# Cross attentions on eight cores: head pairs in groups of 1, 2, 2, 2, 1 in place of 2, 2, 2, 2

## The chip, the cores and the metric

The kernel runs on all eight cores of one Trainium2 chip. Each core computes one element of the batch and exchanges nothing with the others, so all run the same instructions on other data. The metric is the time of one execution in microseconds on the device, taken by the slowest core.

## What is computed

Four layers act in turn on x, which is 56 tokens of 128 features for each batch element, with a context of 1500 rows of 128 features and a condition vector: L0 (a cross attention), L1 (the refine stage), and L2 and L3 (each a self attention, a cross attention and an MLP). The cross attentions of L0, L2 and L3 are what the change is about. Cut from the reference, that of L2:

```python
q_c = _ln(x) @ W_qc + b_qc
kv_c = _ln(context) @ W_kvc + b_kvc
k_c, v_c = jnp.split(kv_c, 2, axis=-1)
# 16 heads of 8 features each
c_attn_w = jax.nn.softmax(jnp.einsum('bhqd,bhkd->bhqk', q_c, k_c) * scale, axis=-1)
c_attn_out = jnp.einsum('bhqk,bhkd->bhqd', c_attn_w, v_c)
x = x + c_attn_out @ W_cproj + b_cproj
```

L1, the refine stage, attends to the same context and then mixes three experts; several of its weight products do not depend on x and are folded into one another beforehand. These folds are qk (key and query weights), fa and fb (value weights into the first expert layer), and wa and wb (the second expert layer into the output weights).

## The kernel before

Every engine has its own list of instructions, written out by hand in order: the blocks `sync`, `gpsimd`, `tensor`, `scalar` and `vector` at the end of the program call the parts of each stage. Engines meet only at counting semaphores (`then_inc`, `wait_ge`), so an engine that waits holds everything behind it in its own list. Functions with a `beside` argument call back at named places, so that work of another stage can be set between the steps of this one.

The 16 heads are 8 pairs, and a pair's 2 x 56 queries make 112 columns (QB). The 1500 keys are 12 chunks of 125. The bank C and the three behind it hold scores, RINGS and the next are a ring of two banks, MIX and OUT are one bank each. A cross attention (class `Cross`) goes through these steps:

- Maxima. `tensor_max` (L667) multiplies a pair's queries with a third of the keys (500 columns) into one of the two ring banks, and `vector_max` (L674) takes the maximum along it. There are 24 such maxima a stage. A maximum's product waits until the one two before it has been read.
- Shift. When the maxima of a group of pairs are there, VectorE negates them and splits them into two bf16 parts (L680, L686, L689), TensorE turns them (`tensor_turn_max`, L697), and ScalarE writes them into two rows of the stacked queries (`scalar_shift`, L703). From then on a product of keys and queries gives the score less its maximum.
- Scores and exponentials. A block is four chunks for the two pairs of a group: eight products in two halves (`tensor_scores`, L717), then one exponential of 896 columns on ScalarE (`scalar_probs`, L727). A group has three blocks, a stage twelve.
- Sums. `tensor_sums` (L743) multiplies the exponentials with the values, to which a column of ones is added, eight products a block into OUT.
- Keep and turn. ScalarE copies the sums of the first three groups between two exponentials and those of the last group at the end (`scalar_keep`, L753). TensorE turns them per group (`tensor_turn`, L762), VectorE takes the reciprocals of the denominators (L772) and scales (L776), TensorE transposes (L827), and the output projection follows (L830).

`Cross.tensor` sets TensorE's order: a maximum ahead of each half block, the sums of a block behind the scores of a later one. In its first stretch, up to place m7, it waits mostly for VectorE; the warming products `keep_warm` (L263), which compute nothing that is used, or value columns of the next chunk (L484) stand there. In L0 the folds wa and wb (L904) stand at the places m1, m2 and m3, and qk, fa and fb (L897, L900) ahead of the stage.

## Time and profile before

| | us |
|---|---|
| median of the three runs shown | 192.06 (189.71 to 194.22) |
| the profiled execution | 192.68 |
| its span on core 0, the slowest | 190.5 |
| spans of its eight cores | 181.7 to 190.5 |
| mean granted TensorE clock, core 0 and core 6 (span 181.7) | 0.919 and 0.991 of full |
| busy on core 0: TensorE, VectorE, ScalarE, GpSimd | 172.6, 112.7, 68.9, 32.1 |

The busy time of TensorE says little alone, since warming products and pipelined ends are in it. The sections behind this one work with instructions in order of time. All times count from the first instruction of the span of the core named. A line such as L667 is the line of the program before; in the changed program the same statement stands some lines further down.

### The profile page before, as it was taken

What the parts mean: (1) busy time and instruction counts of PE and PEld (TensorE: products, weight loads), DVE (VectorE), ACT (ScalarE), POOL (GpSimd) and SP (SyncE); (2) the same over time, 40 slices, a digit from 0 to 9 for tenths busy, and PEclk for the clock granted to TensorE, in tenths of its full rate; (3) what the DMA queues carried; (4) which work ended last, traced back from release to release, by engine and by line L of the source; (5) the groups of instructions that cost most, each with busy time, mean ns of one, the idle gap of its engine ahead of it and who ended that gap; (6) DMA issues with size and microseconds to landing.
All of it is one profiled execution on the core that took longest, in us unless ns stands there. A gap on an engine that the chain in (4) does not pass through costs nothing.

```text
span 190.5 us, 4073 instructions; the slowest of 8 cores (181.7 to 190.5 us)
## 1 busy us (share of the span) xinstructions
PE 172.6 (91%) x1665; PEld 107.8 (57%) x1677; DVE 112.7 (59%) x308; ACT 68.9 (36%) x120; POOL 32.1 (17%) x50
## 2 busy tenths in 40 slices
PE   7698997999899999889899998999869889988995
PEld 2344673766764668645464665657426546656553
DVE  5779649895153434682579992146784599950311
ACT  3275542666601404013113668221211215666010
POOL 7265780000012020330100000012341000000100
PEclk9999998799997999855999999999988999999756
DMA  5995469992000006950000000000289100000000
GB/s 118 278 316 195 104 158 210 308 297 86 3 0 0 0 3 149 219 117 2 3 0 0 3 3 0 3 0 0 58 184 215 30 0 3 2 3 3 0 0 6
DMA packets 4681, 14.68 MB, mean 77 GB/s; under 512 B 834, under 2 KB 1074, under 8 KB 4275
## 3 DMA queue, kind: packets, MB, share of 16 engines
q1 hardware_dynamic: 4228, 13.87, 28.0%
q10 hardware_dynamic: 436, 0.56, 1.2%
q8 instruction: 13, 0.21, 0.5%
q14 instruction: 4, 0.03, 0.0%
HBM read 7.49 MB, written 0.03 MB: 39 GB/s over the span
## 4 chain that ended last, share of the span: by engine, by line
PE 63%; DVE 23%; ACT 4%; DMA 3%; issue 3%; POOL 1%; SPq 0%; DVEq 0%; ACTq 0%; POOLq 0%
DVE max_sb L674 9%; PE ps L263 8%; PE ps L667 8%; PE ps L743 8%; PE ps L717 6%; DMA nat_sb<-ctx_nat 3%; PE ps L475 3%; PE ps L484 3%; PE ps L622 2%; ACT prob_sb L727 2%; PE ps L762 2%; PE ps L1273 2%; PE ps L1265 2%; PE ps L983 1%; DVE bias_row L385 1%
## 5 line engine op out<-in xcount | busy, mean ns | idle before, releaser
L674 DVE TENSOR_REDUCE max_sb<-ps 112x1 f32<-112x500 f32 x72 | 44.8, 672 | 7.2 <-PE ps L667 6.8
L727 ACT ACTIVATE prob_sb<-ps 125x896 f32<-125x896 f32 x36 | 32.6, 912 | 11.6 <-PE ps L717 11.5
L667 PE MATMUL ps<-kstack,qstack 98*112 98x500 bf16 x72 | 29.5, 412 | 2.2 <-DVE max_sb L674 1.8
L263 PE MATMUL ps<-const_sb 128*128 128x512 bf16 x77 | 27.8, 442 | 0.6 <-issue 0.5
L717 PEld LDWEIGHTS ps<-qstack,kstack 98*128 98x128 bf16 x288 | 20.6, 104 | 7.6 <-issue 2.5
L717 PE MATMUL ps<-qstack,kstack 98*128 98x112 bf16 x288 | 24.9, 217 | 0.1
L415 POOL TENSOR_TENSOR ln_rstd<-ln_ve,minus_half 56x1 f32<-56x1 f32 x8 | 4.4, 544 | 107.6 <-DVE ln_ve L408 107.6
L743 PE MATMUL ps<-prob_sb,val_sb 125*32 125x112 f32 x576 | 21.3, 267 | 0.9 <-ACT prob_sb L727 0.5
L667 PEld LDWEIGHTS ps<-kstack,qstack 98*112 98x112 bf16 x72 | 9.4, 131 | 11.6 <-issue 5.8
L743 PEld LDWEIGHTS ps<-prob_sb,val_sb 125*32 125x32 f32 x576 | 13.3, 110 | 3.5 <-issue 1.3
L553 POOL TENSOR_TENSOR part_sb<-rest_sb,part_sb 128x500 bf16<-128x500 f32 x9 | 10.2, 1133 | 26.7 <-DVE part_sb L548 26.6
L263 PEld LDWEIGHTS ps<-const_sb 128*128 128x128 bf16 x89 | 9.4, 116 | 8.3 <-issue 5.3
L523 ACT ACTIVATE part_sb<-ps,col_sb 128x500 bf16<-128x500 f32 x9 | 6.1, 677 | 16.2 <-PE ps L475 16.1
L772 DVE RECIPROCAL o_rate<-ps 56x16 f32<-56x16 f32 x3 | 0.7, 249 | 16.6 <-PE ps L762 16.6
L532 ACT COPY val_sb<-ps 125x512 f32<-125x512 f32 x9 | 5.3, 586 | 13.0 <-PE ps L484 13.0
L703 ACT CAST qstack<-ps 2x224 bf16<-2x224 f32 x12 | 4.0, 334 | 11.3 <-PE ps L697 11.3
L484 PE MATMUL ps<-w_sb,ctxN_sb 128*125 128x128 f32 x48 | 7.1, 283 | 0.0
L484 PEld LDWEIGHTS ps<-w_sb,ctxN_sb 128*125 128x125 f32 x48 | 6.2, 187 | 1.3 <-issue 1.0
L475 PE MATMUL ps<-ctxN_sb,w_sb 128*128 128x500 f32 (+1 forms) x14 | 6.8, 564 | 0.2
L622 PE MATMUL ps<-qpart,select 128*98 128x112 bf16 x72 | 5.3, 217 | 1.7 <-DVE qpart L632 0.9
L541 DVE SCALAR_TENSOR_TENSOR rest_sb<-ps,col_sb,part_sb 128x500 f32<-128x500 f32 x9 | 6.6, 729 | 0.0
L1399 PE MATMUL ps<-zeros 128*128 128x512 bf16 x17 | 5.5, 493 | 1.2 <-DVE zeros L1583 1.2
(226 smaller groups left out, 246.8 us busy)
## 6 DMA issues: line engine op xcount, KB each, us to landing
kstack<-part_sb SPq DMA_DIRECT2D x12, 375.0 KB, 5.6
w_sb<-weights SPq DMA_DIRECT2D x1, 1475.0 KB, 14.9
w_sb<-weights SPq DMA_DIRECT2D x1, 1408.0 KB, 12.3
w_sb<-weights SPq DMA_DIRECT2D x1, 1153.5 KB, 11.2
kstack<-part_sb SPq DMA_DIRECT2D x12, 93.8 KB, 2.2
kstack<-part_sb SPq DMA_DIRECT2D x6, 187.5 KB, 3.4
w_sb<-weights SPq DMA_DIRECT2D x1, 896.0 KB, 8.7
nat_sb<-ctx_nat SPq DMA_DIRECT2D x3, 256.0 KB, 6.6
```

The costliest lines, as they stand in the source:

```text
L263: pe.matmul(ps[:, bank, :], busy[:, 0:D], busy[:, 0:512], start=True, stop=True)
L475: ins = pe.matmul(fill_ps(f"{self.layer}.K{j}")[:, lo:hi], w(self.wkv, 0, D), self.context()[:, j * KB + lo:j * KB + hi], start=True, stop ...
L484: ins = pe.matmul(to[0:CK, c * D:(c + 1) * D], self.context()[:, chunk * CK:(chunk + 1) * CK], w(self.wkv, D, D), start=True, stop=True)
L523: self.s["act"].done(act.activation(part_sb[:, 0, cols], src, ACT.Identity, bias=self.bias()), f"hi{j}")
L541: self.s["dve"].done(dve.scalar_tensor_tensor(rest_sb[:, cols], fill_ps(f"{self.layer}.K{j}")[:, 0:KB], self.bias(), part_sb[:, 0, cols], ...
L553: s.done(pool.tensor_tensor(part_sb[:, 2, cols], rest_sb[:, cols], part_sb[:, 1, cols], ALU.subtract), f"lo{j}")
L622: last = pe.matmul(ps[0:ROWS, bank, at:at + QB], select[:, part, p, :], qpart[:, part, :, :].rearrange("f e q -> f (e q)"), start=(part == ...
L667: pe.matmul(ps[0:QB, RINGS + i % 2, 0:KB], self.queries(p), kstack[:, self.u, p, j * KB:(j + 1) * KB], start=True, stop=True).then_inc(max ...
L674: dve.tensor_reduce(max_sb[:, p, j:j + 1], ps[0:QB, RINGS + i % 2, 0:KB], AX.X, ALU.max).then_inc(max_kept, 1)
L717: last = pe.matmul(ps[:, C + 2 * (n % 2) + c // 2, at:at + QB], kstack[:, self.u, p, k0:k0 + D], self.queries(p), start=True, stop=True)
L727: act.activation(prob_sb[0:CK, n % 3, :, :].rearrange("p (a c) k -> p a (c k)", a=2), ps[0:CK, C + 2 * (n % 2):C + 2 * (n % 2) + 2, 0:2 * ...
L743: last = pe.matmul(ps[32 * quarter:32 * quarter + 2 * VW, OUT, g * QB:(g + 1) * QB], val_sb[:, self.u, b * CB + c, 2 * p:2 * p + 2, :].rea ...
```

## The change

Pairs go through a stage in five groups of 1, 2, 2, 2 and 1 pairs. The groups of one pair have two blocks of six chunks (six products and an exponential of 672 columns), those of two keep three blocks of four, so a stage has thirteen blocks. The maxima are taken pair by pair. TensorE sends one maximum ahead of each half block, and two more ahead of the first group's last sums; the sums always stand behind the scores of the next block, but for the first group. VectorE takes the maxima without a break, and then copies the sums of the first four groups in one piece (`vector_keep`, 448 columns); the last group's sums are kept by ScalarE. The last group uses the columns of the first one's sums, so its sums wait for that copy. Two warming products stand at a new place named wait, ahead of the turn of group 1's maxima, and one behind that of group 0; those at m5, m6 and m7 are gone. The copy of the last third of the values stands behind ScalarE's first shift in L2 and L3. In L0 the folds qk and fa stand behind the first maximum, fb behind the second, wa between the last sums and the last turn, wb ahead of the lead products of the refine stage; ScalarE's copies of wa and wb follow the stage.

Cut to its core:

```diff
-G = PAIRS // GROUP
-BLOCKS = 3
-CB = NC // BLOCKS
+GROUPS = [(0, 1), (1, 3), (3, 5), (5, 7), (7, 8)]
+G = len(GROUPS)
+CB = 4
+CB_ALONE = 6
...
-    L2_cross_norm=5, L2_max_m0=1, L2_max_m5=1, L2_max_m6=1, L2_max_m7=1, L2_mlp=4, L2_mlp_norm=1, L2_mlp_turned=1, L2_own_norm=0,
+    L2_cross_norm=5, L2_max_m0=1, L2_max_mt=1, L2_max_wait=2, L2_mlp=4, L2_mlp_norm=1, L2_mlp_turned=1, L2_own_norm=0,
...
-CONSTS = [("ident", 128), ("head", 8), ("parity", 2), ("own", 2 * D), ("fold", LQ), ("heads", 64)]
+CONSTS = [("ident", 128), ("head", 8), ("parity", 2), ("own", 2 * D), ("fold", LQ), ("heads", 64), ("alone", 2 * VW)]
...
+            @staticmethod
+            def summed(g, rows=slice(0, D)):
+                return ps[rows, OUT, g % (G - 1) * QB:(g % (G - 1) + 1) * QB]
...
+                if (g, c0) == (G - 1, 0):
+                    pe.wait_ge(o_kept, self.at + 1)
...
-            def scalar_keep(self, act, g0, g1):
-                act.wait_ge(sums_made, (self.first + g1) * BLOCKS)
-                act.copy(o_sb[:, g0:g1, :].rearrange("p g q -> p (g q)"), ps[:, OUT, g0 * QB:g1 * QB]).then_inc(o_kept, 1)
+            def vector_keep(self, dve):
+                dve.wait_ge(sums_made, self.at * N_BLOCKS + BLOCKS.index((G - 1, 0, CB_ALONE)))
+                dve.tensor_copy(o_sb[:, 0:G - 1, :].rearrange("p g q -> p (g q)"), ps[:, OUT, 0:(G - 1) * QB]).then_inc(o_kept, 1)
+
+            def scalar_keep_last(self, act):
+                act.wait_ge(sums_made, (self.at + 1) * N_BLOCKS)
+                act.copy(o_sb[:, G - 1, :], self.summed(G - 1)).then_inc(o_kept_last, 1)
...
+                for b in range(N_BLOCKS):
+                    g, c0, _ = BLOCKS[b]
+                    last = b + 1 < N_BLOCKS and BLOCKS[b + 1][0] > g
                     for half in range(2):
-                        more(m + half)
-                        self.tensor_scores(pe, g, b, half)
...
+                        more(sent + 1)
+                        self.tensor_scores(pe, b, half)
+                    if g and last:
                         self.tensor_turn_max(pe, g + 1)
...
+                    beside(f"n{b}")
+                    if not g and last:
+                        self.tensor_sums(pe, b - 1)
+                        more(MAX_OF[1] + 2)
+                        self.tensor_sums(pe, b)
+                        beside("wait")
+                        self.tensor_turn_max(pe, 1)
+                    elif (g, c0) > (1, 0):
+                        self.tensor_sums(pe, b - 1)
+                for g in range(2):
+                    self.tensor_turn(pe, g)
+                self.tensor_sums(pe, N_BLOCKS - 1)
+                for g in range(2, G - 1):
+                    self.tensor_turn(pe, g)
                 beside("kept")
...
-                if at == "m1":
-                    refine.lead["act"].wait(pe, "anchor")
-                    refine.tensor_folds(pe, ("wa",), slice(0, 2))
-                elif at == "m2":
-                    refine.tensor_folds(pe, ("wa",), slice(2, 4))
-                elif at == "m3":
-                    refine.fold["act"].wait(pe, "qk")
+                if at == "m0":
+                    refine.tensor_folds(pe, ("qk", "fa"))
+                elif at == "m1":
+                    refine.tensor_folds(pe, ("fb",))
+                elif at == "mt":
+                    refine.fold["act"].wait(pe, "fb")
...
+                elif at == "kept":
+                    pe.wait_ge(probs_made, N_BLOCKS)
+                    refine.tensor_folds(pe, ("wa",))
+                elif at == "scaled":
                     refine.tensor_folds(pe, ("wb",))
```

Where the instructions stand. First TensorE's list at the opening of L0's cross attention, in the program before. L897 and L900 are the folds qk, fa and fb, L667 a maximum's product, L904 the folds wa and wb, L697 the turn of the maxima, L717 scores:

```order
L897 MATMUL ps<-w_sb 128x128
L900 MATMUL ps<-w_sb 128x512
L900 MATMUL ps<-w_sb 128x387
L667 MATMUL ps<-kstack,qstack 112x500 x2
L904 MATMUL ps<-w_sb 128x128 x2
L667 MATMUL ps<-kstack,qstack 112x500
L904 MATMUL ps<-w_sb 128x128 x2
L667 MATMUL ps<-kstack,qstack 112x500
L904 MATMUL ps<-w_sb 128x128 x2
L667 MATMUL ps<-kstack,qstack 112x500 x4
L697 MATMUL ps<-ident_b,neg_parts 2x112 x2
L667 MATMUL ps<-kstack,qstack 112x500
```

The same place in the changed program, where L675 is the maximum's product, L905 and L908 the folds qk, fa and fb, L705 the turn and L732 scores:

```order
L675 MATMUL ps<-kstack,qstack 112x500
L905 MATMUL ps<-w_sb 128x128
L908 MATMUL ps<-w_sb 128x512
L675 MATMUL ps<-kstack,qstack 112x500
L908 MATMUL ps<-w_sb 128x387
L675 MATMUL ps<-kstack,qstack 112x500 x3
L705 MATMUL ps<-ident_b,neg_parts 2x112
L675 MATMUL ps<-kstack,qstack 112x500
L732 MATMUL ps<-qstack,kstack 128x112 x3
```

Five products for maxima, not eight, stand ahead of the first turn, and three folds stand between them instead of six products of wa and wb.

The end of the same stage on TensorE before, from the turns of the first three groups' sums (L762) over sums (L743) and the lead products of the refine stage (L962) to the transpose (L827):

```order
L762 MATMUL ps<-const_sb,o_sb 56x2x16 x6
L743 MATMUL ps<-prob_sb,val_sb 32x112 x16
L263 MATMUL ps<-const_sb 128x512
L762 MATMUL ps<-const_sb,o_sb 56x2x16 x2
L823 MATMUL ps<-row_sb,ones_row 56x128
L824 MATMUL ps<-w_sb,col_sb 56x128
L962 MATMUL ps<-ones_row,lead_row 128x56 x2
L827 MATMUL ps<-const_sb,o_tok 128x56
```

And changed, where L790 is a turn, L764 are sums, L912 the folds wa and wb, L972 the lead products and L855 the transpose:

```order
L764 MATMUL ps<-prob_sb,val_sb 32x112 x6
L790 MATMUL ps<-const_sb,o_sb 56x16 x2
L790 MATMUL ps<-const_sb,o_sb 56x2x16 x2
L764 MATMUL ps<-prob_sb,val_sb 32x112 x6
L790 MATMUL ps<-const_sb,o_sb 56x2x16 x4
L912 MATMUL ps<-w_sb 128x128 x4
L271 MATMUL ps<-const_sb 128x512
L790 MATMUL ps<-const_sb,o_sb 56x16 x2
L851 MATMUL ps<-row_sb,ones_row 56x128
L852 MATMUL ps<-w_sb,col_sb 56x128
L912 MATMUL ps<-w_sb 128x128 x2
L972 MATMUL ps<-ones_row,lead_row 128x56 x2
```

Two groups' turns moved behind the last sums, and the six products of wa and wb came in, four ahead of the last turn and two ahead of the lead products.

In L2's cross attention TensorE has, in the changed program, from the fifth maximum (L675; L492 is a value product, L271 a warmer) to the turn of group 1:

```order
L675 MATMUL ps<-kstack,qstack 112x500
L492 MATMUL ps<-w_sb,ctxN_sb 125x128
L705 MATMUL ps<-ident_b,neg_parts 2x112
L271 MATMUL ps<-const_sb 128x512
L675 MATMUL ps<-kstack,qstack 112x500
L732 MATMUL ps<-qstack,kstack 128x112 x3
L675 MATMUL ps<-kstack,qstack 112x500
L732 MATMUL ps<-qstack,kstack 128x112 x3
L675 MATMUL ps<-kstack,qstack 112x500
L732 MATMUL ps<-qstack,kstack 128x112 x3
```

Behind these rows follow a fourth maximum and three scores, six sums, two maxima, six sums, two warmers and the turn of group 1.

## Rows read from the trace of the kernel before

**Rows 1.** The page: the chain that ended last, by engine and by line.

```profile
PE 63%; DVE 23%; ACT 4%; DMA 3%; issue 3%; POOL 1%; SPq 0%; DVEq 0%; ACTq 0%; POOLq 0%
DVE max_sb L674 9%; PE ps L263 8%; PE ps L667 8%; PE ps L743 8%; PE ps L717 6%; DMA nat_sb<-ctx_nat 3%; PE ps L475 3%; PE ps L484 3%; PE ps L622 2%; ACT prob_sb L727 2%; PE ps L762 2%; PE ps L1273 2%; PE ps L1265 2%; PE ps L983 1%; DVE bias_row L385 1%
```

**Rows 2.** Timeline of VectorE, core 0: start us, us, instruction, idle before.

```profile
26.46 3.77 DVE L674 TENSOR_REDUCE max_sb<-ps 112x1 f32<-112x500 f32 x6 [4.33 <-PE ps L667]
...
52.40 0.25 DVE L772 RECIPROCAL o_rate<-ps 56x16 f32<-56x16 f32 x1 [3.98 <-PE ps L762]
52.68 0.28 DVE L776 TENSOR_TENSOR o_tok<-ps,o_rate 56x128 f32<-56x128 f32 x1
...
152.04 3.63 DVE L674 TENSOR_REDUCE max_sb<-ps 112x1 f32<-112x500 f32 x6
...
156.10 0.17 DVE L689 TENSOR_TENSOR neg_parts<-neg_sb,neg_parts 112x2 bf16<-112x2 f32 x1
...
175.99 0.25 DVE L772 RECIPROCAL o_rate<-ps 56x16 f32<-56x16 f32 x1 [6.32 <-PE ps L762]
```

**Rows 3.** Timeline of VectorE, core 6, cross attention of L0.

```profile
26.02 3.77 DVE L674 TENSOR_REDUCE max_sb<-ps 112x1 f32<-112x500 f32 x6 [4.34 <-PE ps L667]
...
50.86 0.25 DVE L772 RECIPROCAL o_rate<-ps 56x16 f32<-56x16 f32 x1 [3.99 <-PE ps L762]
```

**Rows 4.** Timeline of ScalarE, core 0, cross attention of L3.

```profile
156.65 0.33 ACT L703 CAST qstack<-ps 2x224 bf16<-2x224 f32 x1 [1.44 <-PE ps L697]
...
171.87 0.44 ACT L753 COPY o_sb<-ps 128x336 f32<-128x336 f32 x1
...
173.59 0.92 ACT L727 ACTIVATE prob_sb<-ps 125x896 f32<-125x896 f32 x1 [0.33 <-PE ps L717]
175.25 0.25 ACT L753 COPY o_sb<-ps 128x112 f32<-128x112 f32 x1 [0.75 <-PE ps L743]
```

**Rows 5.** Timeline of TensorE, core 0, cross attention of L3.

```profile
154.20 0.38 PE L484 MATMUL ps<-w_sb,ctxT_sb 128*125 128x128 f32 x2
...
156.35 0.26 PE L697 MATMUL ps<-ident_b,neg_parts 112*2 112x112 bf16 x2
...
157.16 0.36 PE L717 MATMUL ps<-qstack,kstack 98*128 98x112 bf16 x4
...
162.23 0.59 PE L743 MATMUL ps<-prob_sb,val_sb 125*32 125x112 f32 x16
...
163.71 0.59 PE L743 MATMUL ps<-prob_sb,val_sb 125*32 125x112 f32 x16
...
169.72 0.21 PE L697 MATMUL ps<-ident_b,neg_parts 112*2 112x112 bf16 x1 [0.33 <-DVE neg_parts L689]
...
174.21 0.97 PE L743 MATMUL ps<-prob_sb,val_sb 125*32 125x112 f32 x32
```

**Rows 6.** Timelines of TensorE and ScalarE, core 0, cross attention of L0.

```profile
24.54 1.68 PE L900 MATMUL ps<-w_sb 128*128 128x512 f32 x4
...
27.45 0.61 PE L904 MATMUL ps<-w_sb 128*128 128x128 f32 x4
27.89 0.38 PE L667 MATMUL ps<-kstack,qstack 98*112 98x500 bf16 x1
...
53.57 0.27 PE L827 MATMUL ps<-const_sb,o_tok 56*128 56x56 f32 x1
...
24.52 0.58 ACT L532 COPY val_sb<-ps 125x512 f32<-125x512 f32 x1 [0.41 <-PE ps L484]
```

**Rows 7.** Groups by line: VectorE's copy of turned context.

```profile
L503 DVE COPY ctxN_sb<-ps 128x500 f32<-128x500 f32 x3 | 2.0, 672 | 1.7 <-PE ps L464 1.7
```

**Rows 8.** Timeline of TensorE, core 1, L0's first product with pairs 4 to 7.

```profile
34.93 0.42 PE L667 MATMUL ps<-kstack,qstack 98*112 98x500 bf16 x1 [0.20 <-DMA kstack<-part_sb]
```

**Rows 9.** Stretches of core 0: us, busy PE, PEld, DVE, ACT, POOL, clock, DMA, GB/s.

```profile
28.00:31.40 3.40, 2.39 (x12) 1.02 (x10) 3.30 (x9) 1.09 (x3) 0.00 (x0) 1.00 0.85 203
31.40:35.00 3.60, 3.53 (x32) 2.40 (x36) 3.22 (x6) 1.32 (x3) 0.00 (x0) 0.56 0.97 258
```

More of the change, by code:

```diff
@@ L843, in vector @@
[L843 to L870 removed]
+                beside("shifted")
@@ new lines, in scalar @@
+                for b, (g, c0, _) in enumerate(BLOCKS):
+                    self.scalar_probs(act, b)
+                    if g + 1 < G and c0 == (CB if g else CB_ALONE):
+                        self.scalar_shift(act, g + 1)
+                self.scalar_keep_last(act)
+            def vector(self, dve, beside=lambda at: None):
+                for m in range(N_MAX):
+                    self.vector_max(dve, m)
+                    if m + 1 in MAX_OF:
+                        g = MAX_OF.index(m + 1)
+                        self.vector_negate(dve, g)
+                        self.split_maxima(dve, g, 0)
+                        self.split_maxima(dve, g, 1)
+                beside("maxima")
+                self.vector_keep(dve)
@@ L913, in scalar_folds, with scalar_late_folds @@
                 f["act"].done(act.activation(w_qk[:, :], fill_ps("L1.qk")[:, 0:D], ACT.Copy, scale=D ** -0.5), "qk")
+                f["pe"].wait(act, "fa")
+                f["act"].done(act.copy(w("L1_ev", 0, 512), fill_ps("L1.fa")[:, 0:512]), "fa")
                 f["pe"].wait(act, "fb")
-                f["act"].done(act.copy(w("L1_ev", 0, 512), fill_ps("L1.fa")[:, 0:512]), "fa")
                 f["act"].done(act.copy(w("L1_ev", 512, COMBINED - 512), fill_ps("L1.fb")[:, 0:COMBINED - 512]), "fb")
+            def scalar_late_folds(self, act):
+                f = self.fold
                 f["pe"].wait(act, "wb")
@@ L1345, in _ @@
             keys2.sync(sp)
[L1347 removed]
+            sp.wait_ge(scores_made, N_BLOCKS)
             keys3.sync(sp)
@@ L1440, in _ @@
             cross0.s["dve"].wait(pe, "up1")
-            refine.tensor_folds(pe, ("qk", "fa", "fb"))
             keys0.s["act"].wait(pe, f"V{NJ - 1}")
+            refine.lead["act"].wait(pe, "anchor")
             cross0.tensor(pe, beside_cross0)
@@ L1548, in _ @@
             cross0.scalar(act)
+            refine.scalar_late_folds(act)
             def beside_refine(at):
```

221 lines of the change are left out of this document (93 added, 128 removed).

## The prediction

> **What bounds the kernel now.** I read the shares of the chain that ended last first, then the spans of the cores, then the instructions in order of time around the three cross attentions, and last the granted clock. The chain is 63% TensorE and 23% VectorE, and its three largest lines are the maxima on VectorE (9%), the warming products (8%) and TensorE's products for the maxima (8%) [rows 1]. So TensorE's own order of work sets most of the end, and VectorE sets it where a stage opens. On core 0 the cross attention of L3 runs from its first maximum at 152.04 to the reciprocal at 175.99, 23.95 us; L0's takes from 26.46 to 52.40, 25.94 us, on core 0 [rows 2] and from 26.02 to 50.86, 24.84 us, on core 6 [rows 3], which is also the core with the highest mean clock in the table above. So the slowest core is largely the one with most time at the lower clock level.
>
> Inside a stage three stretches differ. At the start TensorE waits for VectorE: six maxima take 3.63 us, 0.605 us each, then negate and split end 0.6 us later, at 156.27 [rows 2]. The turn of the maxima starts at 156.35, ScalarE's shift at 156.65 ends at 156.98, and the first scores are at 157.16 [rows 4, 5]. In the middle TensorE is full: from the sums at 162.23 to those at 163.71 a block of two maxima, eight scores and eight sums takes 1.48 us [rows 5]. At the end there are no maxima left and ScalarE's exponentials pace the stage: 0.92 us each, the last one 173.59 to 174.51, last sums 174.21 to 175.18, a keep from 175.25 to 175.50, the last turn, the reciprocal at 175.99 [rows 2, 4, 5].
>
> **The change, L2 and L3.** I follow L3 on core 0 and count L2, whose program is the same, like it.
>
> Opening. The products up to the fifth maximum and the value columns between them stay where they are; the last value product stands at 154.20 [rows 5], so TensorE is free at about 154.53. Three maxima end at 152.04 + 3 x 0.605 = 153.86, negate and split at 154.43. The turn goes at 154.53 instead of 156.35, the shift (one pair, taken at the 0.25 us of a 112-column copy) ends at 155.06, and the next product of a maximum (it needs its bank) is at 155.08, so that the first scores start at 155.33: **1.83 us earlier**.
>
> First group to second. Group 1 needs nine maxima. VectorE gives them at 154.35 + 6 x 0.607 = 157.99 and the split at 158.56; it is the same engine at the same rate as before, less one more negate and split. Beside them TensorE has only two blocks of six scores. The second of these ends near 157.40, its exponential (672 columns: between the 0.33 us of 224 columns and the 0.92 us of 896 [rows 4], by the slope 0.72 us) at 158.14. Then come two maxima (the second waits for its bank until 158.09), the sums until 158.73, the two new warmers of 0.21 us each, the turn at 159.16, the shift 0.63 us later, and the first scores of group 1 at 159.87. The earliest possible with the turn straight behind the split is 159.35. Its block ends near 160.50. In the kernel before, TensorE was at 160.70 done with 14 maxima, 24 scores and 8 sums; the new one at 160.50 has 13, 20 and 12. With 0.0625 us a score, 0.065 us a sum and 0.23 us a maximum (the 1.48 us block split up) the rest is 12.52 us before and 12.74 after: 0.22 us more work, 0.20 us earlier. **The 1.83 us are gone by then**, in a gap of TensorE between two small groups. The next block's second maximum and the exponential of block 2 (ends 161.62) hold the sums to 161.72, 0.3 us later than full packing.
>
> Middle. Blocks 3 to 7 run at 1.48 us like before; a turn in each group costs 0.05 us as it did. The wait of 0.33 us for the split of the last group at 169.72 [rows 5] disappears, since the last group's maxima are now due a block later.
>
> End. Five blocks without or nearly without maxima remain instead of four. I get exponentials at 168.21, 169.13, 170.35, 171.70 (behind the last shift), 172.62 and 173.65, the last ending at 174.37, 0.14 us earlier than now. But the keep of four groups is moved to VectorE and behind the sums of block 10 (173.22). VectorE's copy of 500 PSUM columns takes 0.67 us [rows 7], so 448 take 0.61, and the sums of block 11 start at 173.95, not 173.6. Sums 0.39, two turns of 0.24 us (each 4 of the 12 instructions that stand ahead of 174.21 now), sums 0.39: TensorE is at 175.25 (before 175.18). The last keep ends at 175.58 beside the turns of groups 2 and 3 (175.73); one warmer is now exposed (0.21), then the last turn; the reciprocal is at 176.35. **Plus 0.35 us a stage, 0.7 for L2 and L3.** The bounds: if the gap before group 1 were filled and the keep hidden, each stage would gain up to the whole 1.83 us; if the copy, the warmers and the turns queue worse than I have them, plus 0.9.
>
> On the keep there is a rule too. The Trainium skill ("VectorE: DVE Perf Modes", Specifications) says that ScalarE sits closer to PSUM and VectorE closer to SBUF, and its cycle table (the TRN2 errata section) gives 0.59 us on VectorE and 0.52 on ScalarE for 448 columns as an estimate; by it the move costs 0.07 us more a stage than the same copy left on ScalarE, and by the 0.67 us row the same within 0.02. ScalarE's 336 columns in 0.44 us [rows 4] agree with that table.
>
> **The change, L0.** The fold products qk, fa and fb stood ahead of the first maximum, up to 26.05, and now stand behind the first and the second. The first maximum's product can start when the last values are copied (25.10) [rows 6], at 25.18 if its keys are in by then. But qk and fa (0.22 us, and 0.85 of the 1.51 us from 24.54 to 26.05 [rows 6]) hold the second to 26.50, VectorE does it at 26.95, and fb holds the third to 27.40, so three maxima end at 28.45; the turn at 29.10 stands to the stage's later steps exactly as in L3. So the earlier start buys nothing more than L3 has. The keys of pairs 4 to 7 arrive at about 34.9 us on core 1, where a maximum waited 0.20 us for them [rows 8]; the new stage asks for them at 34.7 to 35.0, which costs nothing but stops any larger gain here.
>
> The wa and wb folds stood between the first maxima, where TensorE had gaps. One pair of their products takes 0.44 us of TensorE's queue (27.45 to 27.89) [rows 6]. They now stand in the tail: wa, four products, 0.88 us, between the last sums and the last turn, with the reciprocal waiting; wb, two products, 0.44 us, ahead of the lead products and the transpose of the output, where TensorE is already the later one (the transpose stands at 53.57, while the scaled output is ready at 52.96 [rows 2, 6]). Both count in full: 0.88 + 0.44 = **1.32 us**. Their eviction on ScalarE (0.98 us) moves behind the stage, where ScalarE only waits for TensorE, and is first asked for by the refine stage, so it costs nothing. Taken away from the opening they give back 0.14 us (six maxima took 3.77 us here and 3.63 in L3 [rows 2]). With the 0.35 us of the group form, L0 is 1.32 - 0.14 + 0.35 = **1.5 us longer**. The turns of the normed context stay in the same kind of place, so their cost stays. The constants grow from 546 to 578 columns, 6% of one transfer, which I count as nothing.
>
> **Sum.** 1.5 + 0.7 = 2.2 us. The profiled execution took 192.68 us (span 190.5), so 194.9; the median of the runs shown is 192.06, 0.6 below it, so **194.3 us**.
>
> **The clock.** In L0, TensorE was busy 2.39 of 3.40 us before 31.4 on core 0, and the granted clock was 0.56 in the next 3.6 us [rows 9], most of it at the lower of the two levels, 1.2 GHz. Against core 6 that cost about 1.1 us (25.94 and 24.84 us). The change takes products out of just this stretch, so more cores may fall; in L2 and L3 the stretch 154.5 to 159.9 becomes thinner too. The Trainium skill ("TensorE: Matmul & The Clock Gate", What's actually happening) says that the throttled state is the default and that activity releases it; the trace agrees with the second half at least: the fall came behind the stretch in which TensorE had least to do.
>
> **Rivals.**
> 1. The early start carries through (the other side). The mechanism is one: if the sums and maxima between block 1 and group 1 cover VectorE, so that group 1's scores start before 158.5 rather than at 159.87, each stage keeps over 1.3 us of it. For: the same TensorE work, started 1.83 us earlier. Against: VectorE's 157.99 for nine maxima. Full price -1.83 x 3 + 1.32 - 0.14 = -4.3, 187.8 us; it turns the sum negative from about 0.4 us gained a stage. At 0.6 us a stage it is 191.4. Chance 0.17.
> 2. It cancels, as if the regrouping did nothing for the time: the stages gain 0.4 us each, or the folds hide behind the last keep, 192.1 us. For: between the last sums (175.18) and the last turn TensorE now has only a warmer. Chance 0.18.
> 3. The thinned openings drop the clock in L2 or L3 as well, 1.1 us for each: 195.4 to 196.5 on the slowest core, and with rows queuing worse up to 198. For: what rows 9 show of L0. Against: in L2 and L3 nothing fell in this stretch before. Chance 0.20.
> 4. The forecast: 0.45, by itself 192.8 to 195.8.
>
> **How the numbers follow.** Executions of the same kernel lie from 189.71 to 194.22, so some 1.5 us are added on both sides. Leaving one in ten at either end gives 190.2 to 197.3. About 2%, 3.8 us, is what a measurement of this kernel can tell from no change: faster than 188.2 needs nearly all of rival 1 (0.07); slower than 195.9 takes most of rival 3 and the upper edge of the forecast (0.24); the rest, 0.69, is within 2%.
>
> **What would show it.** In L3 the first scores 3.3 us behind the first maximum (now 5.1); those of group 1 at 7.8 us behind it; the reciprocal at 24.3 us instead of 23.95. In L0 four fold products between the last sums and the last turn, and the reciprocal 0.9 + 0.2 us later than on a core of the same clock. If the reciprocals come under 23 us, the groups pay and I am wrong; if the sums of block 11 do not wait for the keep, that step is wrong; if the slices of L2 and L3 show clock under 0.9, rival 3 is at work.

## The result and the profile after

The changed kernel takes 194.75 us (median of 20 executions, 193.16 to 201.82), the kernel before 192.32 us in the same series: a ratio of 1.0203 with an interval of 1.0146 to 1.026. It is slower, by an amount that lies on the 2% bound. The forecast was 194.3. Executions come in two states, in the slower of which some cores show a lower clock; the ratios here compare fast ones alone, the medians take all, and the profiles of experiments 3, 6, 7, 10 and 12 are of slower ones.

The profiled execution took 194.68 us. The spans of its cores, with the clock, where the kernel before had 181.7 to 190.5 us and 0.919 to 0.991:

```profile
core 0: 190.1 us, clock 0.962
...
core 4: 187.3 us, clock 0.980
...
core 7: 192.5 us, clock 0.956
```

The fastest core lost 5.6 us and the slowest 2.0. The page's chain of the slowest core, which answers to [rows 1]:

```profile
PE 63%; DVE 23%; ACT 4%; issue 4%; DMA 2%; POOL 2%; ACTq 0%; DVEq 0%; POOLq 0%
PE ps L764 10%; PE ps L675 8%; PE ps L271 7%; DVE max_sb L682 6%; PE ps L732 6%; PE ps L483 3%; PE ps L492 3%; ACT prob_sb L742 2%; PE ps L790 2%; DMA nat_sb<-ctx_nat 2%; PE ps L630 2%; DVE bias_row L393 1%; PE ps L1275 1%; DVE xm L437 1%; PE ps L1283 1%
```

The maxima on VectorE went from 9 to 6%, the sums (L764 now) from 8 to 10%: the opening got shorter on VectorE and the end longer on TensorE. In order of time, L3 on core 0, VectorE first (start us, us, instruction, idle before; it answers to [rows 2]):

```profile
153.80 1.86 DVE L682 TENSOR_REDUCE max_sb<-ps 112x1 f32<-112x500 f32 x3
...
160.28 0.17 DVE L697 TENSOR_TENSOR neg_parts<-neg_sb,neg_parts 112x2 bf16<-112x2 f32 x1
...
175.42 0.62 DVE L773 COPY o_sb<-ps 128x448 f32<-128x448 f32 x1 [3.25 <-PE ps L764]
179.00 0.25 DVE L800 RECIPROCAL o_rate<-ps 56x16 f32<-56x16 f32 x1 [2.96 <-PE ps L790]
```

The stage takes 25.20 us from first maximum to reciprocal, not 23.95. TensorE in the same stretch (it answers to [rows 5]):

```profile
157.13 0.31 PE L732 MATMUL ps<-qstack,kstack 98*128 98x112 bf16 x3
...
160.28 0.58 PE L764 MATMUL ps<-prob_sb,val_sb 125*32 125x112 f32 x12
160.79 0.61 PE L271 MATMUL ps<-const_sb 128*128 128x512 bf16 x2
161.32 0.26 PE L705 MATMUL ps<-ident_b,neg_parts 112*2 112x112 bf16 x2
...
162.01 0.37 PE L732 MATMUL ps<-qstack,kstack 98*128 98x112 bf16 x4
...
176.19 0.58 PE L764 MATMUL ps<-prob_sb,val_sb 125*32 125x112 f32 x12 [0.44 <-DVE o_sb L773]
176.70 0.60 PE L790 MATMUL ps<-const_sb,o_sb 128*56 128x16 f32 x8
177.23 0.58 PE L764 MATMUL ps<-prob_sb,val_sb 125*32 125x112 f32 x12
177.74 0.60 PE L790 MATMUL ps<-const_sb,o_sb 128*56 128x32 f32 x8
```

The first scores come 3.33 us behind the first maximum (before: 5.12), those of group 1 at 8.21 us, 1.56 us behind the end of VectorE's split. The sums of block 11 wait 0.44 us for VectorE's keep, and a block of a lone pair takes 0.51 us for its sums (176.19 to 176.70).

To see the whole execution I cut each core's span at five of VectorE's rows, beginning at ScalarE's last copy of L0's values (24.52 us from the start of the span in the column before, 24.71 in the one after; with these the stretches add up to the spans):

| us | before, core 0 (slowest) | after, core 7 (slowest) | all cores before | all cores after |
|---|---|---|---|---|
| last value copy of L0 to new x | 30.46 | 35.64 | 29.4 to 33.7 | 32.0 to 35.6 |
| to the first maximum of L2 | 43.02 | 40.43 | 39.4 to 45.1 | 40.2 to 43.1 |
| stage L2 | 23.95 | 25.21 | 23.95 | 25.20 |
| to the first maximum of L3 | 30.09 | 30.20 | 29.3 to 30.4 | 29.3 to 30.2 |
| stage L3 | 23.95 | 25.22 | 23.95 | 25.20 |
| reciprocal of L3 to the end | 14.51 | 11.09 | 11.1 to 14.5 | 11.0 to 11.1 |

The stages L2 and L3 each lost 1.25 us on every core. L0 lost more than its instructions say, and the last stretch gave 3.4 us back on core 0 without one instruction changed in it. Both are the clock. TensorE's stretches on core 0 (us, busy PE, PEld, DVE, ACT, POOL, clock, DMA, GB/s), before and after:

```profile
174.00:178.00 4.00, 3.63 (x54) 2.36 (x53) 0.94 (x4) 0.76 (x2) 0.00 (x0) 1.00 0.00 0
178.00:182.00 4.00, 4.00 (x17) 1.78 (x15) 1.03 (x5) 0.00 (x0) 0.53 (x1) 0.58 0.00 0
182.00:186.00 4.00, 4.00 (x14) 2.36 (x14) 1.10 (x3) 0.75 (x2) 0.00 (x0) 0.50 0.00 0
```

```profile
178.00:182.00 4.00, 4.00 (x31) 2.51 (x29) 1.64 (x7) 0.10 (x1) 0.11 (x1) 1.00 0.00 0
182.00:186.00 4.00, 3.89 (x22) 1.97 (x20) 1.06 (x3) 0.45 (x2) 0.42 (x1) 1.00 0.00 0
```

Before, most of the MLP of L3 ran at 1.2 GHz on this core. After, the clock stayed at 2.4 GHz on all eight until the last microseconds, and the stretch took 11.0 to 11.1 us on each. In L0's opening it is the other way round, core 3 of the changed kernel:

```profile
28.00:30.00 2.00, 0.99 (x4) 0.35 (x4) 1.90 (x6) 0.41 (x2) 0.00 (x0) 1.00 0.86 200
30.00:32.00 2.00, 1.91 (x13) 0.93 (x13) 2.00 (x4) 0.73 (x1) 0.00 (x0) 0.85 0.97 198
32.00:36.00 4.00, 4.00 (x35) 1.94 (x34) 2.62 (x7) 1.06 (x2) 0.00 (x0) 0.50 1.02 279
```

### The profile page after: what moved, and what is told of

Read it like the earlier page. It is cut to its first block, busy times and chain, and to the rows that moved or that the text cites. A ratio compares the mean times of both kernels' runs of the same rounds, so it can differ in the third digit from the quotient of the medians.

```text
span 192.5 us, 4111 instructions; the slowest of 8 cores (187.3 to 192.5 us)
## 1 busy us (share of the span) xinstructions
PE 173.6 (90%) x1689; PEld 107.3 (56%) x1689; DVE 116.5 (61%) x320; ACT 68.9 (36%) x123; POOL 32.1 (17%) x50
## 4 chain that ended last, share of the span: by engine, by line
PE 63%; DVE 23%; ACT 4%; issue 4%; DMA 2%; POOL 2%; ACTq 0%; DVEq 0%; POOLq 0%
PE ps L764 10%; PE ps L675 8%; PE ps L271 7%; DVE max_sb L682 6%; PE ps L732 6%; PE ps L483 3%; PE ps L492 3%; ACT prob_sb L742 2%; PE ps L790 2%; DMA nat_sb<-ctx_nat 2%; PE ps L630 2%; DVE bias_row L393 1%; PE ps L1275 1%; DVE xm L437 1%; PE ps L1283 1%
## 5 line engine op out<-in xcount | busy, mean ns | idle before, releaser
L682 DVE TENSOR_REDUCE max_sb<-ps 112x1 f32<-112x500 f32 x72 | 45.6, 674 | 9.4 <-PE ps L675 8.7
L742 ACT ACTIVATE prob_sb<-ps 125x896 f32<-125x896 f32 (+1 forms) x39 | 33.2, 856 | 14.0 <-PE ps L732 13.8
L675 PE MATMUL ps<-kstack,qstack 98*112 98x500 bf16 x72 | 30.3, 428 | 2.8 <-DVE max_sb L682 1.2
L271 PE MATMUL ps<-const_sb 128*128 128x512 bf16 x89 | 28.5, 400 | 0.0
L764 PE MATMUL ps<-prob_sb,val_sb 125*32 125x112 f32 x576 | 24.7, 277 | 2.2 <-DVE o_sb L773 1.3
L732 PEld LDWEIGHTS ps<-qstack,kstack 98*128 98x128 bf16 x288 | 21.2, 106 | 9.0 <-issue 3.0
L732 PE MATMUL ps<-qstack,kstack 98*128 98x112 bf16 x288 | 26.1, 221 | 0.2
L764 PEld LDWEIGHTS ps<-prob_sb,val_sb 125*32 125x32 f32 x576 | 14.7, 113 | 6.7 <-ACT prob_sb L742 2.8
L675 PEld LDWEIGHTS ps<-kstack,qstack 98*112 98x112 bf16 x72 | 9.6, 135 | 12.0 <-issue 6.8
L271 PEld LDWEIGHTS ps<-const_sb 128*128 128x128 bf16 x89 | 8.6, 107 | 6.9 <-issue 3.2
L531 ACT ACTIVATE part_sb<-ps,col_sb 128x500 bf16<-128x500 f32 x9 | 6.1, 678 | 14.6 <-PE ps L483 14.4
L712 ACT CAST qstack<-ps 2x224 bf16<-2x224 f32 (+1 forms) x15 | 4.5, 298 | 18.5 <-PE ps L705 18.5
L492 PE MATMUL ps<-w_sb,ctxN_sb 128*125 128x128 f32 x48 | 7.1, 283 | 0.0
L492 PEld LDWEIGHTS ps<-w_sb,ctxN_sb 128*125 128x125 f32 x48 | 6.2, 187 | 1.3 <-issue 1.0
```

Of the source, the lines that this page charges most:

```text
L271: pe.matmul(ps[:, bank, :], busy[:, 0:D], busy[:, 0:512], start=True, stop=True)
L492: ins = pe.matmul(to[0:CK, c * D:(c + 1) * D], self.context()[:, chunk * CK:(chunk + 1) * CK], w(self.wkv, D, D), start=True, stop=True)
L531: self.s["act"].done(act.activation(part_sb[:, 0, cols], src, ACT.Identity, bias=self.bias()), f"hi{j}")
L675: pe.matmul(ps[0:QB, RINGS + i % 2, 0:KB], self.queries(p), kstack[:, self.u, p, j * KB:(j + 1) * KB], start=True, stop=True).then_inc(max ...
L682: dve.tensor_reduce(max_sb[:, p, j:j + 1], ps[0:QB, RINGS + i % 2, 0:KB], AX.X, ALU.max).then_inc(max_kept, 1)
L732: last = pe.matmul(ps[:, C + 2 * (n % 2) + bank, at:at + QB], kstack[:, self.u, p, k0:k0 + D], self.queries(p), start=True, stop=True)
```

## The experiments

My theory after the traces: the group form costs 1.25 us in L2 and L3, half of it at the end (the keep, sums of lone pairs, which go in rounds of four products) and the rest around group 1's first scores; the folds' new places cost L0 time directly and a further 3 us on some cores through the clock. Rivals: the folds' places are harmless and the grouping explains everything; or the losses lie in one wait. In the diffs `-` is the changed kernel, unless the text says the kernel before.

**1. Folds back**, the changed grouping with the folds at their earlier places:

```diff
-                if at == "m0":
-                    refine.tensor_folds(pe, ("qk", "fa"))
+                if at == "m1":
+                    refine.tensor_folds(pe, ("wa",), slice(0, 2))
...
-                elif at == "kept":
-                    refine.tensor_folds(pe, ("wa",))
...
+            refine.tensor_folds(pe, ("qk", "fa", "fb"))
```

> The changed kernel with the five folds of L0 where they stood before the change (qk, fa, fb ahead of the stage, wa and wb between the first maxima); the groups of 1, 2, 2, 2, 1 stay. My theory: wa and wb count in full in the tail, so L0, from its last value copy to x, goes from 32.0 us (core 4) down to about 30.4; L2 and L3 stay at 25.20 us from first maximum to reciprocal. Median about 193.2 us. Rival, the folds are hidden in the tail and L0 is longer by the form of its groups: L0 stays within 0.3 us of 32.0 and the median at 194.8.

Measured: 195.62 us beside 193.29, ratio 1.0096 (1.0003 to 1.0189). The median is not the 193.2 that I expected, and it is above the rival's 194.8 too. In the profiled execution, the fastest of the ten, L0 takes 30.1 to 30.7 us on all eight cores, as expected. In the nine others the slowest core took 191.1 to 198.8 us; where it lost its time no trace shows. The same stretch of core 3 as above, with wa's products in it and the clock up:

```profile
28.00:30.00 2.00, 1.58 (x12) 1.07 (x10) 1.90 (x7) 0.81 (x3) 0.07 (x1) 1.00 0.78 192
30.00:32.00 2.00, 1.75 (x13) 1.05 (x14) 1.94 (x4) 0.91 (x3) 0.00 (x0) 1.00 0.96 195
32.00:36.00 4.00, 3.59 (x47) 2.08 (x47) 3.77 (x9) 1.35 (x3) 0.00 (x0) 1.00 0.90 189
```

**2. Folds only**, the kernel before with wa and wb moved to the tail of L0:

```diff
-                    refine.tensor_folds(pe, ("wa",), slice(0, 2))
...
+                elif at == "kept":
+                    refine.tensor_folds(pe, ("wa",))
...
+                    refine.tensor_folds(pe, ("wb",))
```

> The kernel before with one part of the change alone: wa moved between the last sums and the last turn, wb ahead of the lead products, their copies behind the stage. My theory: L0, from the last value copy to x, goes from 29.4 us (cores 2, 4, 6) to about 30.9, L2 and L3 stay at 23.95 us, median about 193.7 us. Rival (hidden folds): 29.4 to 29.7 and no change of the median. Rival (the opening of L0, thinned by the missing folds, brings the clock down on more cores): more than four of eight cores show a slice of L0's opening at 0.6 or lower, and L0 takes 32 us on those.

Measured: 195.35 us, ratio 1.0135 (1.0069 to 1.0201). L0 takes 31.9 us on two cores and 33.6 to 35.6 on the other six, the stages 23.96 us, and the last stretch 12.4 to 14.6 us on all eight. The clock fell in L0's opening on all eight cores, on the two with 31.9 us as well, only for less long. Core 3, one of these two:

```profile
30.00:32.00 2.00, 1.36 (x8) 0.57 (x9) 1.90 (x6) 0.34 (x1) 0.00 (x0) 1.00 0.97 197
32.00:34.00 2.00, 2.00 (x16) 1.35 (x14) 1.73 (x4) 0.70 (x1) 0.00 (x0) 0.51 0.97 194
34.00:36.00 2.00, 2.00 (x27) 1.21 (x25) 1.57 (x5) 1.14 (x2) 0.00 (x0) 0.64 0.69 174
```

So the folds alone make most of the loss in L0, directly and by the clock, and the gain at the end is not theirs.

**3. Last bank**, the last group's sums of L2 and L3 in a ring bank, so that they need not wait for the keep:

```diff
-            def summed(g, rows=slice(0, D)):
+            def summed(self, g, rows=slice(0, D)):
+                if self.at and g == G - 1:
+                    return ps[rows, RINGS, 0:QB]
...
-                    pe.wait_ge(o_kept, self.at + 1)
+                    if self.at:
+                        pe.wait_ge(max_kept, (self.at + 1) * N_MAX)
+                    else:
+                        pe.wait_ge(o_kept, self.at + 1)
```

> The changed kernel, with the last group's sums of L2 and L3 in a ring bank that is free by then, so that they do not wait for VectorE's keep of the first four groups. My theory: the wait of 0.44 us before the sums of block 11 goes, and the stage of L2 and L3 goes from 25.20 to about 24.7 us each; L0 stays. Median about 193.8. Rival (the keep only fills time that the last exponential would take): the sums of block 12 wait for their exponential instead and the stage stays at 25.1 to 25.2 us.

Measured: 194.62 us, ratio 1.0043 (0.999 to 1.0097). The stages take 24.69 us: the wait for the keep is worth 0.51 us each.

**4. Eight and four**, a lone pair's blocks of 8 and 4 chunks:

```diff
-CB_ALONE = 6
+CB_ALONE = 8
```

> The changed kernel, with the two blocks of a lone pair cut into 8 and 4 chunks, not 6 and 6. In the profile six sums of a lone pair took 0.51 us, as long as eight sums of two pairs. Theory 1, a lone pair's sums go in rounds of four, and six take two rounds: now 0.52 and 0.26 us, four blocks a stage save 0.5 us of TensorE, and the stage goes from 25.20 to 24.6 to 24.9 us, the larger part of it at the end. Theory 2, a lone pair's sums cost 0.085 us each whatever the block: 0.68 and 0.34 us, no gain, and the stage stays at 25.2 or grows by up to 0.3 us through the longer first exponential.

Measured: 196.36 us, ratio 1.0121 (1.0016 to 1.0225). The stages take 24.82 us, 0.38 less. The end of L3 on core 0:

```profile
175.62 0.59 PE L764 MATMUL ps<-prob_sb,val_sb 125*32 125x112 f32 x16 [0.54 <-DVE o_sb L773]
...
176.67 0.40 PE L764 MATMUL ps<-prob_sb,val_sb 125*32 125x112 f32 x8
177.00 0.60 PE L790 MATMUL ps<-const_sb,o_sb 128*56 128x32 f32 x8
```

Eight chunks' sums take 0.52 us, six took 0.51, and four take 0.33 (0.26 expected). So six cost as much as eight, which a price per product refuses; that the sums go in rounds of four is the reading that fits, though a single round took more than half of two.

**5. No fillers at the wait** for group 1's maxima in L2 and L3:

```diff
-    ... L2_max_wait=2, ... L3_max_wait=2, ...
+    ... L2_max_wait=0, ... L3_max_wait=0, ...
```

> The changed kernel with the two filler products at the wait for group 1's maxima in L2 and L3 taken away (L2_max_wait and L3_max_wait 2 to 0). Two readings of group 1's first scores at 8.2 us after the first maximum, 0.4 us later than forecast. If the fillers stand on the path (TensorE reaches the turn of group 1's maxima late), the stages L2 and L3 fall from 25.20 to about 24.8 us each. If VectorE's sixteen reductions are what ends the wait, the turn stays where it is, the stages stay at 25.2 and TensorE is idle for the 0.4 us instead. A third: with TensorE idle there, more cores show a fallen clock in L2 or L3 and the kernel gets slower. I expect the second, ratio to the kernel before 1.02.

Measured: 194.14 us, ratio 1.0114 (1.0067 to 1.0162). My expectation was wrong, its first reading right: the stages take 24.76 us. On core 0 VectorE and TensorE now meet:

```profile
161.29 0.16 DVE L697 TENSOR_TENSOR neg_parts<-neg_sb,neg_parts 112x2 bf16<-112x2 f32 x1
...
161.51 0.26 PE L705 MATMUL ps<-ident_b,neg_parts 112*2 112x112 bf16 x2
```

The turn stands 6.71 us behind the first maximum (154.80), where it stood at 7.52, and only 0.06 us behind the end of VectorE's split (161.45). So TensorE was late here in the changed kernel, not VectorE. The turn came 0.81 us earlier, and 0.44 us of that reach the end of the stage: that is what the two fillers cost on the path.

**6. Combined**: 1, 3 and 4 together.

> The changed grouping with three repairs together: the folds of the refine stage back at their earlier places, the last group's sums of L2 and L3 in a ring bank without the wait for the kept sums, and the lone pairs' blocks of 8 and 4 chunks in place of 6 and 6. If the terms add, the stages L2 and L3 come to 24.3 to 24.4 us each (25.20, less 0.51 and less 0.38) and L0 from the last value copy to the new x to 29.8 to 30.3 us; spans of 185 to 187.5 us on every core and a ratio to the kernel before of about 1.00. If the gains overlap (both act on the same wait at the end of the stage), the stages stay at 24.7 us and the ratio is near 1.005. If the grouping were a loss by itself in the end, through something outside these terms, the ratio would stay at 1.01 or above.

Measured: 199.66 us, ratio 1.0242 (1.0174 to 1.0311). I expected about 1.00. The stages came to 24.23 us, as the terms add, and L0 to 30.2 to 31.5 us on seven cores (29.8 to 30.3 expected), and yet the kernel has the highest median of all. In L0's opening the clock fell on no core, but on five it fell at L0's end: from the reciprocal to the new x they took 3.3 to 4.3 us, the others 2.59. More time went into two stretches in which nothing was changed: 46.4 to 48.4 us from L0's new x to the first maximum of L2 on four cores (40.0 on core 0), and 14.5 to 14.8 us in the last stretch on three. Core 1, where the clock fell at the end of L0:

```profile
50.00:52.00 2.00, 1.69 (x38) 1.34 (x39) 0.16 (x1) 0.53 (x2) 0.00 (x0) 1.00 0.03 8
52.00:56.00 4.00, 4.00 (x24) 2.03 (x23) 0.75 (x3) 0.08 (x1) 0.00 (x0) 0.75 0.00 0
56.00:60.00 4.00, 4.00 (x17) 3.24 (x18) 1.87 (x6) 0.00 (x0) 0.55 (x1) 0.50 0.00 0
```

**7. End fill**, the kernel before with more fillers at the end of L3's cross attention:

```diff
-    L3_part2=1, L3_query=1, L3_tail0=1, L3_tail1=2,
+    L3_part2=1, L3_query=1, L3_tail0=3, L3_tail1=2, L3_fill=1,
...
+                elif at in ("2b", "3a", "3b"):
+                    keep_warm(pe, "L3_fill", RINGS)
```

> The kernel before with more filler products around the end of L3's cross attention: three in place of one ahead of the last turn, and one in each of the last three gaps of TensorE (ahead of the sums of blocks 8, 10 and 11). If the fall of the clock in the final stretch (12.4 to 14.5 us from the reciprocal of L3 to the end on six of eight cores, 11.1 on the other two) comes from TensorE's gaps at the end of the cross attention, which the new grouping fills, the stretch takes 11.1 to 11.5 us on nearly all cores, the L3 stage grows by at most 0.4 us, and the kernel is 1 to 2 us faster than before (ratio about 0.99). If the clock falls there for what stands earlier or for what other cores draw, the stretch stays at 12.4 to 14.5 us on most cores and the ratio is 1.00 or a little above.

Measured: 191.62 us, ratio 0.996 (0.9924 to 0.9997). The last stretch takes 11.1 us on all eight cores of the profiled execution, with no other change than the filler products. But they cost 1.09 us of the stage (25.05) where I allowed 0.4: those at 3a and 3b, ahead of the sums of blocks 10 and 11, stood where TensorE did not wait and push it back 0.32 us each, and the two more ahead of the last turn make most of the rest. Whether the products or the longer stage held the clock up, this experiment does not tell.

**8. ScalarE keeps**: the keep of four groups back on ScalarE, behind the exponential of block 11:

```diff
-                dve.tensor_copy(o_sb[:, 0:G - 1, :]
+                act.copy(o_sb[:, 0:G - 1, :]
```

> The changed kernel with the sums of the first four groups kept by ScalarE, behind the exponentials of block 11, instead of by VectorE; one part of the change undone. ScalarE has a gap of 0.47 us there and its copy of this size takes about 0.45 us where VectorE's takes 0.62. If so, TensorE's wait of 0.44 us for the kept sums shortens by 0.15 to 0.25 us, the stages L2 and L3 come to about 25.0 us, and the ratio is 1.015 to 1.02. If the copy pushes the last exponentials back instead, the last sums start 0.1 to 0.4 us later and the stages come to 25.2 to 25.5 us; then moving this copy to VectorE was right.

Measured: 194.72 us, ratio 1.0146 (1.0118 to 1.0175), stages 25.11 us, 0.09 less than with VectorE; I had expected 0.15 to 0.25.

```profile
173.13 0.53 ACT L773 COPY o_sb<-ps 128x448 f32<-128x448 f32 x1
173.56 0.74 ACT L742 ACTIVATE prob_sb<-ps 125x672 f32<-125x672 f32 x1
```

ScalarE needs 0.53 us for what took VectorE 0.62, and the gap before the last exponential hides most of it.

**9. Opening fill**, the changed kernel with six fillers where TensorE waits in L0's opening:

```diff
-    L0_part0=1,
+    L0_open=3, L0_max=1, L0_part0=1,
...
+                elif at in ("m2", "m3"):
+                    keep_warm(pe, "L0_max", C + 3)
                 elif at == "mt":
+                    keep_warm(pe, "L0_max", C + 3)
...
+            keep_warm(pe, "L0_open", C + 3)
             keys0.s["act"].wait(pe, f"V{NJ - 1}")
```

> The changed kernel with six filler products in the opening of L0 (three ahead of the wait for the last value copy, one behind each of maxima 2 and 3, one behind the turn of the first maxima), at places where TensorE waits. The folds stay in the tail of L0. If the clock falls there because the opening lost the folds' products, fewer cores fall than the five of eight of the changed kernel: L0 takes 31.9 to 32.4 us from the last value copy to the new x on at least seven cores, and the kernel is 1 to 2 us faster than the changed one (ratio to the kernel before 1.005 to 1.015). If the fall has another cause (the folds' place in the tail, transfers, what other cores do), L0 stays at 34.8 to 35.6 us on about five cores and the ratio at 1.015 to 1.02. The stages L2 and L3 stay at 25.2 us.

Measured: 193.3 us, ratio 1.0007 (0.9964 to 1.005), better than I expected. L0 takes 31.8 to 32.3 us on all eight cores. Core 3 once more:

```profile
28.00:30.00 2.00, 1.57 (x7) 0.46 (x6) 1.90 (x6) 0.42 (x2) 0.00 (x0) 1.00 0.91 207
30.00:32.00 2.00, 1.89 (x15) 0.99 (x15) 2.00 (x4) 0.73 (x1) 0.00 (x0) 1.00 0.95 195
```

Products that compute nothing do what the folds did, so what the opening lost with the folds was TensorE's work as such.

**10. Small end fill**, as 7 with two fillers more instead of five:

```diff
-    L3_part2=1, L3_query=1, L3_tail0=1, L3_tail1=2,
+    L3_part2=1, L3_query=1, L3_tail0=2, L3_tail1=2, L3_fill=1,
...
+                elif at == "2b":
+                    keep_warm(pe, "L3_fill", RINGS)
```

> The kernel before with two filler products more in L3 instead of the five of the larger form: two in place of one ahead of the last turn and one ahead of the sums of block 8. The five cost 1.09 us of the L3 stage and every core's final stretch took 11.1 us. If two are enough, the L3 stage takes 24.2 to 24.4 us, the final stretch 11.1 us on at least seven cores, and the ratio to the kernel before is 0.985 to 0.993. If they are too few, the final stretch stays at 12.4 to 14.5 us on half the cores and the ratio is 1.00.

Measured: 192.05 us beside 192.5, ratio 0.9892 (0.9837 to 0.9948). By the ratio it is a little faster than the kernel before; the two medians lie only 0.2% apart. The L3 stage takes 24.05 us; the last stretch takes 11.1 us on four cores and 12.4 on four, which is fewer than the seven that I expected at 11.1, and none shows the 14.5 us that two had before. L0 is the same program here as in the kernel before and in experiment 7, and the clock fell in its opening on one core where it fell on four and on five there; so a part of what this execution gained is not the fillers'.

**11. Folds back, no fillers at the wait**: 1 and 5 together.

> The changed grouping with the folds back at their earlier places and without the two filler products at the wait for group 1's maxima. The two repairs act at separate places: 30.1 to 31 us for L0 and 24.76 us for each of the stages L2 and L3, the final stretch 11.1 us; ratio to the kernel before 1.000 to 1.006. With 8/4 blocks and the last sums in a ring bank these stages were shorter still, but the clock then fell behind L0 on five of eight cores. If that fall comes from the folds' early place alone (TensorE thin at the end of L0), it shows here too: 44 to 48 us between the new x of L0 and the first maximum of L2 on four or more cores, and a ratio of 1.015 or more. If it comes from the shorter end of the stage, the 40 to 43 us of the folds-back kernel stay.

Measured: 195.31 us beside 192.5 (190.77 to 199.71), and no ratio, as single cores stood out in five of the six executions. The profiled one is the best of them, 190.77 us: L0 30.1 to 31.2 us, stages 24.76, last stretch 11.1. In the five others one to three cores took 191.4 to 197.6 us while the median core stayed at 185 to 188. Where those cores lost their time no trace shows; I suspect the end of L0, where the clock fell in experiment 6, and where the profiled execution shows it on one core, core 3 (3.57 us from the reciprocal to the new x, 2.59 on the others).

**12. Opening fill, no fillers at the wait, last bank**: 9, 5 and 3 together.

> The changed kernel with three edits at separate places: the six filler products in the opening of L0, no fillers at the wait for group 1's maxima of L2 and L3, and the last group's sums of L2 and L3 in a ring bank. The folds stay in the tail of L0. If the terms add: L0 31.8 to 32.3 us on nearly all cores, the stages L2 and L3 24.2 to 24.3 us each (25.20, less 0.44 and less 0.51), the final stretch 11.1 us, and a ratio of about 0.99 to the kernel before. A rival: a stage with fewer products on TensorE pays in the clock, as the combined kernel did behind L0; then more than two cores show over 31 us between L2's reciprocal and L3's first maximum or over 12 us in the final stretch, and the ratio is above 1.00.

Measured: 194.75 us, ratio 1.0229 (1.0122 to 1.0335). I expected about 0.99. L0 took 31.8 to 32.7 us and the stages 24.25, as the terms add, but the rival's sign showed: the last stretch took 14.6 to 14.7 us on four of eight cores. Fewer products cannot be all of its reason, since experiment 5 has the same ones in L3 and no such core. Its cores spread from 184.6 to 191.5 us in the profiled execution and from 185.0 to 195.0 in the others. Core 0:

```profile
174.00:178.00 4.00, 3.75 (x56) 2.66 (x53) 1.16 (x4) 0.98 (x2) 0.00 (x0) 1.00 0.00 0
178.00:182.00 4.00, 4.00 (x18) 2.02 (x17) 1.31 (x6) 0.00 (x0) 0.54 (x1) 0.69 0.00 0
182.00:186.00 4.00, 4.00 (x15) 2.34 (x14) 0.56 (x2) 0.36 (x1) 0.00 (x0) 0.50 0.00 0
```

## Why the prediction came out as it did

The total was 0.45 us off, and that is luck: the work on the path grew by 5.1 us where the sum had 2.2, and changes of the clock, for which the sum had no term, took about as much back. Its terms, on cores whose clock did not fall:

**L2 and L3: forecast +0.35 us a stage, measured +1.25.** The direction and each wait were right, the sizes not. The first scores came 3.33 us behind the first maximum (3.29 forecast). Group 1's first scores came at 8.21 us, not 7.83: I let the two sums of the lone group take 0.39 us, and they take 0.51, and the next turn queued behind them and the fillers (experiment 5: 0.44 us). At the end I had the sums of block 11 at 21.9 us and found 22.39; from there two lone sums at 0.51 instead of 0.39, two turns at 0.53 instead of 0.48, and the last keep bring 25.20 instead of 24.31. The step that failed first is the term "sums 0.39": a lone pair's six products were priced by the product, and they cost as much as eight (experiment 4). It stands four times in a stage, up to 0.48 us of the 0.90 that were missed; the rest is the queue behind the fillers and the slower turns. None of the repairs brought the stage below the old 23.95: experiments 6 and 12, with two each, reach 24.23 and 24.25. The step "the sums of block 11 start behind the keep" was right, and is worth 0.51 us (experiment 3). For that copy the cycle table of the Trainium skill ("VectorE: DVE Perf Modes", the TRN2 errata section) gives, as an estimate, 0.59 us on VectorE and 0.52 on ScalarE. The rows show 0.62 and 0.53, and the move cost 0.09 us a stage (experiment 8). Two figures of the forecast are wrong and change nothing: its steps from 173.95 add up to 175.21, not 175.25, and the constants grow from 514 to 546 columns.

**L0: forecast +1.5 us, measured +2.6.** Core 4 after against core 6 before, from the last value copy's start to the new x: 32.02 against 29.38. With the folds back (core 4 there) the first maximum to the reciprocal takes 25.93 us and before 24.84 [rows 3], so the group form costs 1.09 where I had 0.35, as in L2 and L3 (the eight cores with the folds back lie between 25.60 and 26.17, so this is known to some 0.3 us). The folds, core 4 of the changed kernel:

```profile
50.45 0.60 PE L790 MATMUL ps<-const_sb,o_sb 128*56 128x32 f32 x8
50.98 1.16 PE L912 MATMUL ps<-w_sb 128*128 128x128 f32 x8
52.28 0.38 PE L790 MATMUL ps<-const_sb,o_sb 128*56 128x16 f32 x4
...
53.30 0.71 PE L912 MATMUL ps<-w_sb 128*128 128x128 f32 x4
53.94 0.65 PE L972 MATMUL ps<-ones_row,lead_row 2*128 2x56 f32 x4
```

From the turns to the last turn it is 1.83 us, with the folds back 0.85 (51.68 to 52.53): wa costs 0.98, forecast 0.88. wb costs 0.64, forecast 0.44. The earlier start was rightly given nothing: the opening gives back 0.07 us, forecast 0.14.

**The clock: forecast as a risk, twice mis-sized.** The sum carried no term for it. That more cores may fall in L0 came true by one core only in this execution (five of eight, four before), but a fall costs 2.8 to 3.6 us where three of the four cores before had lost 1.1 to 1.2, and the fourth, core 7, 4.3. Experiments 1, 2 and 9 tie it to the missing products. Rival 3, a fall in the openings of L2 and L3, did not come: no stretch of these stages shows it. And the step that I did not have at all is the last stretch, where the clock rose: 3.4 us back on core 0. Between the two slowest cores of the table the account is: terms on the path 2 x 1.25 + 2.6 = 5.1; the fall in L0's opening 2.5 more (3.6 for 1.1); the stretch up to L2, in which core 0 had fallen too, 2.6 less; the last stretch 3.4 less; the rest 0.3 to 0.4; together 2.0 us.

**The rivals.** The early start did not carry through: 1.8 us were gained by the first scores and gone by group 1, as forecast. "It cancels" is refused by +1.25 us a stage. The time lies in the stated range, with the ratio on the very bound between "within 2%" and "slower".

## What to carry to other kernels

When a group is made smaller, do not price its small matrix products by the piece: here six cost as much as eight. Read a change by stretches on every core, not by the slowest core's total: here +5 us of work showed as +2.4. Before products are moved out of a thin stretch, or a stage is shortened, look at what the granted clock does behind it, and try a few fillers in the gaps: six in L0's opening took the changed kernel from a ratio of 1.0203 to 1.0007, and two in the old kernel gave the lowest ratio here, 0.9892, with medians 0.2% apart.

## What the runs showed of the hardware that I had not expected

The profiles of the changed kernel and of the twelve experiments can be set beside that of the kernel before. Cores whose clock fell: in L0's opening those with a slice of 2 us at 0.7 or lower between 28 and 44 us (the others show 1.00 in all of these slices), in the last stretch those above 12 us.

| kernel | stage L3, us | fell in L0's opening | fell in the last stretch |
|---|---|---|---|
| before | 23.95 | 4 of 8 | 6 of 8 |
| 2, folds only | 23.96 | 8 | 8 |
| 10, small end fill | 24.05 | 1 | 4 |
| 6, combined | 24.23 | 0 | 3 |
| 12, fill and bank | 24.25 | 0 | 4 |
| 3, last bank | 24.69 | 5 | 0 |
| 5 and 11, no fillers at the wait | 24.76 | 2 and 0 | 0 |
| 4, eight and four | 24.82 | 4 | 0 |
| 7, end fill | 25.05 | 5 | 0 |
| 8, ScalarE keeps | 25.11 | 5 | 0 |
| after; 1, folds back; 9, opening fill | 25.20 | 5, 0, 0 | 0 |

L0's opening sorts by its products. With the new grouping and the folds late, 21 of 40 cores fell (after, 3, 4, 5, 8), with the folds early or the fillers in none of 40 (1, 6, 11 and 9, 12). In the old grouping 10 of 24 fell with the folds early, the counts of one program lying between 1 and 5, and 8 of 8 with wa and wb late. What the five kernels without a fall had in the opening did not keep the clock up later: five cores of experiment 6 and one of 11 fell at L0's end.

With an L3 stage of at most 24.25 us 25 of 40 cores fell in the last stretch, with one of 24.69 us or more none of 72, whichever grouping and whatever made the stage longer. On the cores that fell, a gain of 0.5 us in the stage was paid with 1.3 to 3.7 us behind it. More products kept the clock up in experiment 7, but they are not all of it: experiment 12 has the same products in L3 as experiment 5 and 0.51 us less of waiting, and four of its cores fell where none of 5 did, though the two ran on different chips. What quantity decides is open, and each kernel was profiled once; that the stage's length goes with it in fourteen kernels is a pattern, not a cause.
